# Two transformer layers on one core: layer 0's routing arithmetic and output scaling move from VectorE to Pool and ScalarE

### Which function is being tuned?

```python
xn = _layernorm(x)
# attention, 16 heads of 8: softmax over 1024 keys
scores = einsum('bqhd,bkhd->bhqk', q * SCALE, k)
probs = softmax(scores, axis=-1)
out = einsum('bhqk,bkhd->bqhd', probs, v).reshape(b, s, d) @ Wo.T + bo
# experts
logits = xn @ Wg.T + bg
topw, topi = top_k(softmax(logits), 2)
topw = topw / sum(topw)          # with two experts: from exp(second - first logit)
o_e = (silu(gate_e) * up_e) @ w2_e.T   # for each expert e; output = sum of topw * o_e
```

### What does the change do?

Pool takes layer 0's routing arithmetic except for the maximum, its index and the copies of the ranks, and scales the outputs. ScalarE copies each turned output from PSUM to a ring of four in SBUF; VectorE inverts the sums of four half units in one instruction; Pool sends four indirect DMAs in a half unit where it sent eight in a row. The exponential of the logit gap and the weights are computed once for all batches after the attention. TensorE waits for the staged copy where it waited for the scaling.

```diff
+            def stage_out(y):                                  # ScalarE
+                act.wait_ge(o_turned, y + 1)
+                if y >= O_RING and y % O_RING == 0:
+                    act.wait_ge(norm_done, y)
+                o = psum[:, AUX_BANK, :].rearrange("p (n c) -> p n c", n=QT * GH)
+                act.activation(o_st[:, y % O_RING, :].rearrange("p (n c) -> p n c", c=VW), o[:, :, 0:VW], ACT.Copy).then_inc(o_staged, 1)
...
-                            if (z, s, h) == (2, 4, 1):
-                                gap_power(0, b)
+                            if h == 2 and s == 5 and b * Z + z >= 1:
+                                stage_out(b * Z + z - 1)
...
                 pe.wait_ge(o_copied, y + 1)
                 if y:
-                    pe.wait_ge(norm_done, y)
+                    pe.wait_ge(o_staged, y)
...
-            def route_step(b, z, j, link):                     # VectorE
-                if (z, j) == (1, 8):
-                    pick(0, b, link)
-                if (z, j) == (1, 26):
-                    pick_experts(0, link)
-                if (z, j) == (2, 26):
-                    weigh(0, b, link)
-                if (z, j) == (4, 2):
-                    keep_ranks(0, b, AUX_BANK)
-                if (z, j) == (4, 8):
-                    place(0, b, link)
-                if (z, j) == (4, 26):
-                    place_rows(0, b, link)
-                if (z, j) == (5, 8):
-                    place_tiles(0, b, link)
-
-            def normalise(y):
...
+            def invert_sums(n):
+                dve.wait_ge(o_staged, (n + 1) * O_RING)
+                if n:
+                    dve.wait_ge(norm_done, n * O_RING)
+                o = o_st[:, :, :].rearrange("p r (n c) -> p (r n) c", c=VW)
+                dve.reciprocal(rsum[:, :, :, :].rearrange("p r q h -> p (r q h)"), o[:, :, HD]).then_inc(sums_inverted, 1)
...
+                        if (z, j) == (1, 8):
+                            best(b)
+                        if (z, j) == (1, 26):
+                            best_experts(b)
+                        if (z, j) == (4, 2):
+                            keep_ranks0(b)
                         if j == 2 and (z + 1 < Z or not last):
                             whole_maximum(b, z + 1)
-                        if b * Z + z and j == 5 * GH + 1:
-                            normalise(b * Z + z - 1)
-                        route_step(b, z, j, route)
+                        if j == 26 and b * Z + z and z % O_RING == 0:
+                            invert_sums((b * Z + z) // O_RING - 1)
...
+            def send_beside(b, first):                         # Pool
+                pool.wait_ge(rows_ready[0], b + 1)
...
+                for i in range(first, first + SENDS_BESIDE):
+                    at = bass.IndirectOffsetOnAxis(ap=row_of[:, 0, b, i:i + 1], axis=0)
+                    pool.indirect_dma_start(rows_dram[b], at, xn_all[:, b * NT + i % NT, :], None).then_inc(sent[0], 16)
+
+            def attention(b):
+                for z in range(Z):
+                    y = b * Z + z
+                    if y + 1 < B * Z:
+                        negated(y + 1, (y + 1) % HALVES)
+                    if z == 0 and b:
+                        send_beside(b - 1, 3 * SENDS_BESIDE)
+                    if z == 2:
+                        pick_experts(b)
+                    if z == 4:
+                        place(b)
+                        place_rows(b)
+                    if z == 5:
+                        place_tiles(b)
+                    if z >= 5:
+                        send_beside(b, (z - 5) * SENDS_BESIDE)
+                    if y and z % O_RING == 0:
+                        normalise(y // O_RING - 1)
...
+            dve.wait_ge(tiles_ready[0], B)                     # VectorE, before the experts of layer 0
+            weigh0(route)
             experts0(0, True, None)
```

More of the change, by code:

```diff
@@ L74 @@
 ROWS = TILES * P
-LN_LINKS, SPLIT_LINKS, NM_LINKS, MPN_LINKS = 3, 2, 4, 2
-PICK_LINKS, WEIGH_LINKS, PLACE_LINKS = 5, (4, 5), 13
-ROUTE_LINKS = [PICK_LINKS + n + PLACE_LINKS for n in WEIGH_LINKS]
+LN_LINKS, SPLIT_LINKS, MPN_LINKS = 3, 2, 2
+PICK_LINKS, WEIGH_LINKS, PLACE_LINKS = 5, 5, 13
+ROUTE_LINKS = PICK_LINKS + WEIGH_LINKS + PLACE_LINKS
+SENDS_BESIDE = 4
+O_RING = 4
+WEIGH0_LINKS = 3
 E_BITS = (E - 1).bit_length()
@@ L164, in two_layers @@
         oT = sb("oT", [P, QH], F32)
-        rsum = sb("rsum", [P, QT, GH], F32)
+        gap0 = sb("gap0", [P, B * NT, 3], F32)
         logit = sb("logit", [P, NT, E], F32)
@@ L206, in two_layers @@
         gst = spare[:, 7 * D:7 * D + 3]
+        n_o, n_sum, n_diff = O_RING * QT * GH * VW, O_RING * QT * GH, TILES * E
+        o_st = spare[:, 0:n_o].rearrange("p (r n) -> p r n", r=O_RING)
+        rsum = spare[:, n_o:n_o + n_sum].rearrange("p (r q h) -> p r q h", r=O_RING, q=QT)
+        diff = spare[:, n_o + n_sum:n_o + n_sum + n_diff].rearrange("p (t e) -> p t e", e=E)
         mp_st = sb("mp_st", [P, 8], F32)
@@ L251, in two_layers @@
         qk_ready, qk_copied, split_link, parts_ready, parts_stored = (
-            sem("qk_ready"), sem("qk_copied"), [sem(f"split_link{i}") for i in range(2)],
+            sem("qk_ready"), sem("qk_copied"), sem("split_link"),
             [sem(f"parts_ready{i}") for i in range(2)], [sem(f"parts_stored{i}") for i in range(2)])
@@ L256, in two_layers @@
         nm_stored = [sem(f"nm_stored{i}") for i in range(2)]
[L257 to L261, removed]
+        ascores, amax_done, small_link, nm_ready, nm_turned, nm_copied = (
+            sem("ascores"), sem("amax_done"), sem("small_link"), sem("nm_ready"), sem("nm_turned"), sem("nm_copied"))
+        picked, sums_inverted = sem("picked"), sem("sums_inverted")
+        scores, exp_done, pv_done, o_copied, o_turned, o_staged, norm_done = (
+            sem("scores"), sem("exp_done"), sem("pv_done"), sem("o_copied"), sem("o_turned"), sem("o_staged"),
+            sem("norm_done"))
         f_loaded, fT_ready, fT_copied = sem("f_loaded"), sem("fT_ready"), sem("fT_copied")
         x_kept, rows_zeroed, sent = sem("x_kept"), sem("rows_zeroed"), [sem(f"sent{i}") for i in range(2)]
-        route_link, ranks_copied, logits_ready, gap_ready, gap_exp, picks_ready, ranks_ready, rows_ready, tiles_ready = (
+        route_link = sem("route_link")
+        ranks_copied, logits_ready, gap_ready, gap_exp, picks_ready, ranks_ready, rows_ready, tiles_ready = (
             [sem(f"{n}{i}") for i in range(2)]
-            for n in ("route_link", "ranks_copied", "logits_ready", "gap_ready", "gap_exp", "picks_ready", "ranks_ready",
+            for n in ("ranks_copied", "logits_ready", "gap_ready", "gap_exp", "picks_ready", "ranks_ready",
                       "rows_ready", "tiles_ready"))
@@ L516, in chain @@
                 return link
+            link = chain(small_link, 0)
             pool.wait_ge(const_fill, 5)
@@ L521, in _ @@
             for b in range(0, B):
-                link = chain(split_link[1], b * SPLIT_LINKS)
                 part, rest = qk_parts[:, 1, :, :], q_k_f[1][:, :]
@@ L531, in negated @@
             def negated(y, parity):
-                link = chain(nm_link, y * NM_LINKS)
                 parts = nm[:, parity, 0:SPLIT * GH * QT].rearrange("p (h s q) -> p h s q", h=GH, s=SPLIT)
@@ L544, in negated, with normalise @@
                 pool.tensor_tensor(part[2], nm_rest[:, :, :], part[1], ALU.subtract).then_inc(nm_ready, 1)
[L546 to L550, removed]
+                pool.wait_ge(nm_ready, y + 1)
+            def normalise(n):
+                pool.wait_ge(sums_inverted, n + 1)
+                pause()
+                for y in range(n * O_RING, (n + 1) * O_RING):
+                    b, g, half = y // Z, y % Z // HALVES, y % HALVES
+                    dst = attn[:, b * NT + half * QT:b * NT + (half + 1) * QT, g * GH * HD:(g + 1) * GH * HD]
+                    o = o_st[:, y % O_RING, :].rearrange("p (q h c) -> p q h c", q=QT, h=GH)
+                    pool.tensor_tensor(dst.rearrange("p q (h d) -> p q h d", h=GH), o[:, :, :, 0:HD],
+                                       rsum[:, y % O_RING, :, :].unsqueeze(3).to_broadcast([P, QT, GH, HD]), ALU.mult).then_inc(norm_done, 1)
+                pool.wait_ge(norm_done, (n + 1) * O_RING)
@@ new lines, in pick_experts @@
+            def pick_experts(b):
+                pool.wait_ge(picked, b * 2 + 2)
+                pause()
+                pool.tensor_tensor(gap0[:, b * NT:(b + 1) * NT, 0], top[:, :, 1], top[:, :, 0], ALU.subtract).then_inc(gap_ready[0], 1)
+                link(pool.tensor_copy(topf[:, :, :], topi[:, :, 0:TOP]))
+                for r in range(TOP):
+                    t = pool.tensor_tensor(placed[:, r, :, :], iota_f[:, :].unsqueeze(1).to_broadcast([P, NT, E]),
+                                           topf[:, :, r:r + 1].to_broadcast([P, NT, E]), ALU.subtract)
+                link(t)
```

(114 more changed lines are left out.)

### What did one profiled run look like?

One profiled execution on the slowest core, in us unless ns is written; L12 is line 12 of the kernel. 1 busy time (PEld: TensorE's weight loads), 2 busy tenths in 40 slices (PEclk: granted clock), 3 DMA queues, 4 the chain that ended last, 5 costly groups with the idle time before them and its releaser, 6 DMA issues.

```text
span 1299.5 us, 27039 instructions
## 1 busy us (share of the span) xinstructions
PE 1167.4 (90%) x9360; PEld 568.2 (44%) x9393; DVE 904.0 (70%) x2086; ACT 841.1 (65%) x1530; POOL 345.9 (27%) x628
## 2 busy tenths in 40 slices
PE   2888999999999999999999998989889999999990
PEld 2531222222222222222222223778767777777770
DVE  3778999999999999999999950254554253644021
ACT  2422878888887888888878787334656466465440
POOL 4331010121210302112103032040724547632404
PEclk9865999999999999999999999989989999999995
DMA  9331000000100101001000311444312322321312
GB/s 321 131 129 39 8 27 28 20 24 27 43 27 3 43 28 35 16 21 43 28 2 18 111 39 42 114 126 110 111 46 61 89 66 78 92 77 49 98 34 73
DMA packets 84859, 80.37 MB, mean 62 GB/s; under 512 B 10590, under 2 KB 70294, under 8 KB 84729
## 3 DMA queue, kind: packets, MB, share of 16 engines
q1 hardware_dynamic: 75004, 61.42, 15.6%
q0 software_dynamic: 8192, 16.79, 4.4%
q10 hardware_dynamic: 1536, 0.43, 0.2%
HBM read 42.53 MB, written 35.69 MB: 60 GB/s over the span
## 4 chain that ended last, share of the span: by engine, by line
PE 54%; DVE 28%; ACT 5%; issue 5%; POOL 3%; DMA 3%; SPq 1%; POOLq 0%; DVEq 0%; ACTq 0%
DVE mpart L1399 22%; PE psum L925 11%; PE psum L959 10%; PE psum L1113 5%; PE psum L1091 5%; PE psum L898 5%; PE psum L1104 3%; PE psum L1010 3%; PE psum L1146 2%; POOL v_all L571 2%; PE psum L938 1%; PE psum L1164 1%; ACT probs L707 1%; PE psum L1094 1%; PE psum L1076 1%
## 5 line engine op out<-in xcount | busy, mean ns | idle before, releaser
L1399 DVE TENSOR_REDUCE mpart<-psum 128x1 f32<-128x512 f32 x1024 | 628.1, 683 | 17.1 <-PE psum L898 16.0
L692 ACT ACTIVATE probs<-psum 128x512 f32<-128x512 f32 x1024 | 551.9, 596 | 116.2 <-PE psum L959 109.2
L898 PE MATMUL psum<-ring 51*128 51x512 bf16 x1024 | 364.6, 399 | 27.9 <-DVE mpart L1399 18.8
L959 PE MATMUL psum<-ring 51*128 51x512 bf16 x1024 | 320.8, 384 | 5.0 <-DMA ring<-nmT 4.7
L925 PE MATMUL psum<-probs,v_all 128*9 128x256 f32 x4096 | 311.6, 382 | 0.4 <-ACT oT L680 0.4
L504 POOL TENSOR_TENSOR pool_pause<-ident 128x1 f32<-128x1 f32 x172 | 35.0, 204 | 610.4 <-DVE mx L1406 554.7
L707 ACT ACTIVATE probs<-psum 128x512 f32<-128x512 f32 x168 | 97.9, 595 | 134.8 <-PE psum L1104 82.0
L571 POOL DMA_INDIRECT v_all<-outs_dram,row_of x128 | 122.9, 960 | 177.6 <-DMA outs_dram<-probs 134.1
L898 PEld LDWEIGHTS psum<-ring 51*128 51x128 bf16 x1024 | 87.1, 93 | 154.7 <-DVE mpart L1399 151.1
L959 PEld LDWEIGHTS psum<-ring 51*128 51x128 bf16 x1024 | 67.5, 93 | 198.2 <-ACT probs L692 160.7
L925 PEld LDWEIGHTS psum<-probs,v_all 128*9 128x9 f32 x4096 | 64.4, 88 | 149.9 <-issue 98.3
(11 more groups left out here) (204 smaller groups left out, 1014.8 us busy)
## 6 DMA issues: line engine op xcount, KB each, us to landing
probs<-rows_dram SPq DMA_DIRECT2D x48, 256.0 KB, 3.0
outs_dram<-probs SPq DMA_DIRECT2D x48, 256.0 KB, 2.4
rows_dram<-ring SPq DMA_DIRECT2D x12, 512.0 KB, 6.2
qk_parts_dram<-attn SPq DMA_DIRECT2D x8, 768.0 KB, 3.6
ring<-qk_parts_dram SPq DMA_DIRECT2D x64, 96.0 KB
ring<-qk_parts_dram SPq DMA_DIRECT2D x64, 64.0 KB
x_sb<-_attn_hidden_states_dram SPq DMA_DIRECT2D x4, 512.0 KB, 7.0
ring<-qk_parts_dram SPq DMA_DIRECT2D x64, 32.0 KB
```

Source lines behind the costliest of these rows:

```text
L692: act.activation(probs[:, step % PSLOTS, h, :], psum[:, S_BANK + n % S_RING, :], ACT.Exp).then_inc(exp_done, 1)
L898: pe.matmul(psum[:, A_BANK + j % A_RING, :], ring[rows, g, 0, h % HH, q0:q0 + P], ring[rows, g, 1, h % HH, kh * BANK:(kh + 1) * BANK], sta ...
L959: pe.matmul(psum[:, S_BANK + n % S_RING, :], ring[rows, g, 1, h % HH, s * P:(s + 1) * P], ring[rows, g, 0, h % HH, half * QH:(half + 1) * ...
L1399: return dve.tensor_reduce(mpart[:, y % 2, kh, h, qt:qt + 1], psum[:, A_BANK + j % A_RING, :], AX.X, ALU.max).then_inc(amax_done, 1)
```

### How long did it take before?

| | us |
|---|---|
| median of three executions | 1303.71 (1302.88 to 1308.55) |
| profiled execution, its own time | 1301.36 |
| its span in the trace | 1299.5 |
| TensorE busy in the span | 1167.4 (90%) |
| VectorE busy | 904.0 (70%) |
| ScalarE busy | 841.1 (65%) |
| Pool busy | 345.9 (27%) |
| start of the first and of the last reciprocal of the sums | 159.6 and 805.2, 31 half units: 20.8 each |

### Did it help?

Change in run time: -3.0%.

The changed kernel takes 1263.8 us (median of four executions, 1262.2 to 1267.4) against 1303.3 us (four, 1301.2 to 1308.6): the ratio is 0.970, 95% interval 0.966 to 0.975. The profiled execution took 1262.22 us, its span is 1260.2 us.

The account below looks back on a forecast made before the run. VectorE was taken to bound layer 0's attention and to give up about 33 us (14 scaling, 23 routing, about 4 added), of which 28 arrive with ScalarE close behind: 1303.7 - 28 = 1276 us, 8 times in 10 between 1267 and 1292.

Parts of the forecast that it names:

- VectorE bounds the attention: Layer 0's attention: VectorE sets the pace, 32 row maxima making 19.4 us of a half unit of 20.8 us.
- VectorE gives up about 33 us: 14 of scaling, 23 of routing, less 4 added: VectorE in layer 0's attention: the moved work frees about 33 us, 1.1 us of a half unit, leaving 19.7 us.
- Only 28 of the 33 us arrive, as ScalarE is next at 18.8 + 0.3 us and the rings pass stalls on: ScalarE in attention: 19.1 us a half unit, close to VectorE's 19.7, coupled through rings of three banks; 28 us expected.
- Nothing outside the attention changes: Outside layer 0's attention: the forecast sum has no term; its whole 28 us gain comes from the attention.
- The way to the other side, Pool too late with the negated maxima: On Pool, negated maxima delayed in program order: TensorE waits 1.5 us each half unit, about 1315 us; slower chance 0.06.

### Where the prediction was right and where it failed

The main cause of the gain is that VectorE has less to do: 33.0 of the 39.3 us between the two profiled executions lie in the attention (from ScalarE's first output copy to its last), where VectorE sets the pace, and they are what the moved instructions cost there. The prediction said faster, and named the right engine, but forecast 28 us where 39.5 were measured (1276 us against 1263.8, below its range). Two steps failed: 5 us were taken off for ScalarE that were not lost, and the 6.3 us outside the attention had no term. With the first put right the forecast would have been 1271 us, and the time still 7 us below it; the second is what takes it out of the range.

**VectorE bounds the attention.** Right. Its row maxima waited 17.1 us in all before and after. Four small instructions put back on it in each half unit (one of the 32 pieces of the attention), which delay the next maximum by 0.33 us, made a half unit without routing 0.34 us longer and the attention 9.7 us, about 29 times 0.33.

**VectorE gives up about 33 us: 14 of scaling, 23 of routing, less 4 added.** Right in the sum. Between the first and last output copy of ScalarE the time fell from 655.0 to 622.0 us. With the routing moved alone it fell by 21.5 us (forecast 23, less the small instructions added); moving the scaling too brought the other 11.5 (forecast 14, less the reciprocals added). A half unit without routing went from 20.42 to 19.93 us, which is the 0.49 us read from the timeline before.

**Only 28 of the 33 us arrive, as ScalarE is next at 18.8 + 0.3 us and the rings pass stalls on.** This is the term of the sum that failed. The 18.8 us between output copies without maxima were taken for ScalarE's limit, but in them ScalarE waits for TensorE. It starts exponentials 0.48 us apart where their blocks lie ready, and most of these 32 start 0.49 to 0.73 us apart; by that, its own limit is an estimated 16 us. The staging copy, which holds the exponentials up by 0.17 us, is made up within the next few exponentials: 18.82 us before and after, not 0.3 longer. With the copy made twice in each half unit the attention took 621.9 us against 622.0. So nothing is to be taken off the 33.

**Nothing outside the attention changes.** Wrong. The prediction put this at nothing without a reason, and the two profiled executions differ by 6.3 us there. 4.4 us lie behind the attention, where the granted clock of TensorE dips to 0.50 in four places before (from 807, 848, 872 and 947 us, 17 us in all) and in one after (908 us, 7 us). The first eight expert matmuls show the size of a dip: 3.53 us before, 1.99 us after. Only 0.3 us are seen to be the change's own: ahead of the experts TensorE waits 0.38 us for the staged copy where it waited 0.67 for the scaling. A second trace of the kernel before took only 491.0 us behind the attention against 491.2 of the changed kernel, and had three dips inside the attention instead, which came to 660.2 us. Counted over both parts the two traces of before take 1150.7 and 1151.2 us, the changed kernel and its variant with two staging copies 1113.2 and 1113.3. That is 37 to 38 us: 33.0 of VectorE, and some 4 to 5 that stand with dips of the clock.

The span and the mean granted clock of every execution say the same. The kernel before took from 1296.4 us (span) at a mean granted clock of 0.955 to 1310.3 at 0.941 in 21 executions, the changed kernel 1260.2 to 1265.4 at 0.959 to 0.955 in four. At an equal 0.955 there are 1296.4 and 1297.0 us against 1263.1 and 1265.4: 31 to 34 us are left, about the share of VectorE, and the rest of the gain goes with the clock.

**Part of the dips goes with the routing.** In the attention TensorE waits behind each burst, a run of small instructions that VectorE does between two maxima: 1.31 us behind the search of the experts before, 0.43 us now, since the one-hot arithmetic no longer stands behind it. Four traces with the routing on Pool show no dip at all in the attention; of four with the routing on VectorE one shows none, and the others two, three and nine. With the scaling moved and the routing left on VectorE, the reciprocal in front of the row numbers, TensorE waited 1.30 to 1.43 us eight times, the clock fell to 0.50 behind each, and the kernel took 1300.1 us, a gain of 2.6. The same instructions in shorter bursts gave 1288.2 us, a gain of 15.9; some 3 of the 12 to 13 us between the two are the new place of the reciprocal. That shows the bursts as the cause of most dips there. What brings the changed kernel its last 4 to 5 us is not shown: they go with a higher granted clock, but most of its missing dips lie behind the attention in one trace of before and inside it in the other, and behind the attention the eight traces vary between 490.6 and 496.0 us with little regard to the kernel. The 1.9 us ahead of the attention stay open; the first copy starts anywhere from 145.9 to 148.8 us in the eight traces, and in the two of the kernel before at 148.8 and 145.9.

The Trainium skill, in "TensorE: Matmul & The Clock Gate", the part on the HAM clock gate, says that a clock gate with only two levels, 1.2 and 2.4 GHz, follows how busy TensorE has recently been, and that the number of slow matmuls at the start of one kernel varies from run to run. The traces agree with two levels that vary between executions: they show 1.00 and 0.50, and the same wait of 1.31 us left 1.00 in one execution of the kernel before and was followed by 0.50 in another.

**The way to the other side, Pool too late with the negated maxima.** It did not happen: TensorE waited 4.7 us in all for the negated maxima to arrive, in the trace of before and in that of the changed kernel. Timeline of Pool in the changed kernel where it has most to do; the scaling of four half units, then the negated maxima, the tile table and the sends:

```profile
384.22 1.50 POOL L564 TENSOR_TENSOR attn<-v_cur 128x128 f32<-128x128 f32 x4
389.19 0.19 POOL L514 TENSOR_TENSOR pool_pause<-ident 128x1 f32<-128x1 f32 x1 [3.47 <-DVE mx L1504]
...
391.08 0.22 POOL L553 TENSOR_TENSOR nm<-nm_rest,nm 128x16 bf16<-128x16 f32 x1
391.39 0.70 POOL L608 TENSOR_SCALAR over<-v_cur 128x192 f32<-128x192 f32 x1
...
396.24 0.19 POOL L617 CAST words<-tile_e 128x3 int32<-128x3 f32 x1
```

Pool is idle for 3.47 us and waits for VectorE's maxima, not the other way round; the negated maxima are done 2.1 us after they can start, and only then come 5 us of tile table. Its busy time rose from 345.9 to 408.7 us and none of it is seen in the length of a half unit. The moved work did not slow VectorE either: the mean maximum is 683 ns in both traces. The Trainium skill, in "SBUF — State Buffer", the section on two separate sides, says that Pool and VectorE share one pair of ports, which one instruction at a time locks; VectorE takes part only with an instruction in a two-port mode or with two SBUF inputs. The maxima have one input, and it lies in PSUM; by that, the unchanged 683 ns agree.

### What carries over to other kernels?

Where one engine sets the pace of a loop, each microsecond taken from it counts whole, so long as the others wait in every turn. Whether the next engine is near is read from its waits, and not from the length of a turn in which the first engine has nothing to do, since a third may set that. A burst of small instructions on the pacing engine can cost more than its length when TensorE stands still behind it: cut it in pieces some blocks apart, or move it away, before counting what other changes gain. When the time moves more than the sum says, look at the granted clock stretch by stretch, in a second trace of the unchanged kernel, and as a mean over every execution.

### What did the runs show of the hardware?

Behind a wait of TensorE of 1.3 to 1.4 us in otherwise dense work the granted clock fell from 1.00 to 0.50 for 3 to 7 us, but not each time: eight times out of eight with the scaling moved alone, two out of eight in the two traces of the kernel before. Eight matmuls of the values took 1.04 us then against 0.62. Two orders of the same instructions, the scaling moved and the routing left on VectorE in long or in short bursts, lie 12 us apart (1300.1 and 1288.2 us), most of it with the dips.

Four multiplications of 128x128 with a broadcast factor took 1.50 us on Pool from SBUF, 0.37 us each, where one took 0.29 us on VectorE from PSUM. The tile table, packed in words, that takes VectorE four instructions and 0.89 us (409.17 to 410.06) takes Pool ten and 5.0 us (391.39 to 396.43); sums by halves stand there for VectorE's two reductions, and the pauses between the links and a part of a comparison are included. On an engine with nothing urgent to do, that cost no time here.
